# Constant rows of k by DMA, and the feed-forward's output bias by one-row matmuls

**Profiler page.** The page is one execution under the profiler, slowest core; times in us unless marked ns, Lnnn a source line. Parts: engine busy times, 40 slices in busy tenths (PEclk is TensorE's granted clock), DMA queues, the critical chain, the costliest instruction groups (busy, mean ns, idle before and its releaser), DMA issues. The chain is left out here.

```text
span 631.1 us, 5340 instructions; the slowest of 8 cores (626.2 to 631.1 us)
## 1 busy us (share of the span) xinstructions
PE 470.2 (75%) x1774; PEld 166.7 (26%) x1788; DVE 531.1 (84%) x478; ACT 279.4 (44%) x421; POOL 281.4 (45%) x184
## 2 busy tenths in 40 slices
PE   1492589999999999857847776667577667677777
PEld 0250012222222222433412322222122222222533
DVE  5964978899889872577699999999999999999565
ACT  1130047778778789224463433343334422221042
POOL 5632190003202000052277587655866998552061
PEclk9996559999999999969778798999979998988959
DMA  8127664220220000000089000000000000000002
GB/s 225 27 63 180 174 153 103 69 66 8 67 68 9 15 20 17 1 0 0 3 248 293 0 1 0 0 1 0 1 1 0 0 0 1 1 0 0 1 0 66
DMA packets 25563, 29.68 MB, mean 47 GB/s; under 512 B 7888, under 2 KB 21104, under 8 KB 25152
## 3 DMA queue, kind: packets, MB, share of 16 engines
q1 hardware_dynamic: 25536, 29.35, 17.3%
HBM read 21.99 MB, written 5.41 MB: 43 GB/s over the span
## 5 line engine op out<-in xcount | busy, mean ns | idle before, releaser
L1073 POOL TENSOR_TENSOR scan_in<-scan_dtx,scan_b 128x1024 f32<-128x1024 f32 x63 | 167.6, 2672 | 64.2 <-DVE scan_h L1141 58.6
L527 DVE TENSOR_REDUCE attn_maxima<-attn_p 128x1 f32<-128x1024 f32 x128 | 150.0, 1218 | 27.0 <-PE attn_p L691 24.8
L613 ACT ACTIVATE attn_probs<-attn_p 128x512 f32<-128x512 f32 x256 | 132.6, 622 | 66.8 <-PE attn_p L703 52.6
L1339 PE MATMUL scan_y_sum<-scan_hc,const_ident 128*128 128x512 f32 x256 | 140.8, 677 | 1.1 <-DVE y L1157 1.1
L1141 DVE TENSOR_TENSOR_SCAN scan_h<-scan_decay_odd,scan_in 128x1024 f32<-128x1024 f32 x32 | 101.7, 3180 | 0.4
L1327 PE MATMUL scan_c_wide<-scan_c,const_pick 48*128 48x512 bf16 x128 | 26.3, 407 | 81.8 <-DVE scan_hc L1150 77.5
L1244 ACT ACTIVATE scan_decay_odd<-y,const_a 128x1024 f32<-128x1024 f32 x32 | 36.8, 1149 | 94.1 <-DVE scan_h L1141 94.1
L1150 DVE TENSOR_TENSOR scan_hc<-scan_h,scan_c_wide 128x1024 f32<-128x1024 f32 x64 | 76.2, 1191 | 0.5 <-PE scan_c_wide L1327 0.5
L1141 DVE TENSOR_TENSOR_SCAN scan_h<-scan_decay,scan_in 128x1024 f32<-128x1024 f32 x32 | 72.9, 2277 | 0.1
L689 PE MATMUL attn_p<-attn_k,attn_q_lo 64*128 64x512 bf16 x128 | 55.1, 432 | 22.7 <-DVE attn_maxima L527 11.1
L717 PE MATMUL attn_p<-attn_probs,attn_v 128*32 128x512 f32 x512 | 69.1, 612 | 0.9 <-ACT attn_probs L613 0.8
(11 more groups left out here) (170 smaller groups left out, 569.1 us busy)
## 6 DMA issues: line engine op xcount, KB each, us to landing
scan_b<-b_rows SPq DMA_DIRECT2D x3, 2048.0 KB, 17.9
qk_parts<-attn_parts SPq DMA_DIRECT2D x16, 256.0 KB
attn_q_lo<-qk_parts SPq DMA_DIRECT2D x24, 128.0 KB, 3.0
attn_q_hi<-qk_parts SPq DMA_DIRECT2D x24, 128.0 KB, 3.8
attn_k<-qk_parts SPq DMA_DIRECT2D x24, 128.0 KB, 5.8
scan_b<-b_rows SPq DMA_DIRECT2D x4, 512.0 KB, 5.8
const_x<-x SPq DMA_DIRECT2D x2, 512.0 KB, 6.0
out<-const_x SPq DMA_DIRECT2D x4, 256.0 KB, 2.2
```

Of the source, the lines that this page charges most:

```text
L527: nc.vector.tensor_reduce(maxima[i][:, c:c + 1], psM[m % 2][:, :], AX.X, ALU.max, negate=True)\
L613: nc.scalar.activation(probs[s % 2][:, h, :], psT[BANK[GH * s + h]], ACT.Exp, scale=SCALE)\
L1073: nc.gpsimd.tensor_tensor(ins[:, n % NU, :], dtx[:, d % NDX, :], bb[:, s, :], ALU.mult).then_inc(in_ready, 1)
L1339: nc.tensor.matmul(psY[:, cols], const.ident[:, :], hc[:, n % NGB, cols], start=s == 0, stop=s == NS - 1).then_inc(summed, 1)
```

**Old kernel.**

| | us |
|---|---|
| median of 3 runs | 633.55 (630.87 to 656.4) |
| profiled execution, its own time | 632.86 |
| its span, slowest core | 631.1 |
| spans of the eight cores | 626.2 to 631.1 |
| busy: VectorE | 531.1 (84%) |
| busy: TensorE, matmuls | 470.2 (75%) |
| busy: GpSimd | 281.4 (45%) |
| busy: ScalarE | 279.4 (44%) |

**Computes.**

```python
x = x + attention(layernorm(x))        # 16 heads of 16, low-rank k and v, softmax
x = x + ffn(layernorm(x))
x = x + selective_scan(layernorm(x))   # 512 channels, 16 states
x = x + ffn(layernorm(x))

def ffn(x):                            # D = 256, M = 64, INNER = 16
    s = einsum('btd,dm->btm', x, Win) + bin_
    h = relu(s[..., None] * W1 + b1)
    g = einsum('btmh,mh->btm', h, W2) + b2
    return einsum('btm,md->btd', g, Wout) + bout
```

**Change tried.** Two memsets of GpSimd on k go. In their place GpSimd fills a block of 32 x 512 ones at the start, and SyncE issues two DMAs ahead of the constant loads that write it to the rows of k that are read (3 rows of the first half of the keys, 32 rows of the second), for all 16 heads. The output bias is loaded as one row, not as 128. The four additions of GpSimd in each feed-forward go; TensorE instead multiplies a row of 128 ones with the bias row, once for each of the eight output tiles, and the output products are accumulated on top. Six of these matmuls stand ahead of the pile, and two behind its first matmul, since their bank holds s until ScalarE has read it.

```diff
--- before.py
+++ after.py
@@ -143,7 +143,8 @@
         self.w1, self.b1, self.w2 = (sb(n, [P, INNER]) for n in ("w1", "b1", "w2"))
         self.w2_diag = sb("w2_diag", [P, len(PE_WEIGHS), P])
         self.wout = [sb(f"wout{h}", [P, D]) for h in range(2)]
-        self.bout = sb("bout", [P, D])
+        self.bout = sb("bout", [1, D])
+        self.ones = sb("ones", [1, P])
 
         self.x_w, self.dt_w = sb("x_w", [P, CB, DI]), sb("dt_w", [P, CB, DI])
         self.bc_w = sb("bc_w", [P, CB, 2 * NS])
@@ -161,7 +162,7 @@
             (self.wo, "woT"), (self.win, "win"), (self.x_w, "x_wT"), (self.dt_w, "dt_wT"), (self.bc_w, "bc_wT"),
             (self.conv_w, "conv_w"), (self.a, "a_log"), (self.out_w, "out_wT"))]
         pairs += [(t[:, :], w[n]) for t, n in ((self.dt_b, "dt_b"), (self.conv_b, "conv_b"), (self.skip, "d_skip"))]
-        pairs.append((self.bout[:, :], w["bout"].rearrange("(o c) -> o c", o=1).to_broadcast([P, D])))
+        pairs.append((self.bout[:, :], w["bout"].rearrange("(o c) -> o c", o=1)))
         for h in range(2):
             rows = slice(h * M, (h + 1) * M)
             pairs += [(t[rows, :], w[n]) for t, n in ((self.w1, "w1"), (self.b1, "b1"), (self.w2, "w2"),
@@ -229,6 +230,7 @@
         q_lo = [st.sb(f"q_lo{g}", [LO_ROWS, GH, HALF], BF16) for g in range(NG)]
         q_hi = st.sb("q_hi", [P, NG, GH, HALF], BF16)
         k = st.sb("k", [P, NG, GH, T], BF16)
+        edge = st.sb("edge", [32, HALF], BF16)
         maxima = [st.sb(f"maxima{i}", [P, 32]) for i in range(2)]
         maxT = [st.sb(f"maxT{i}", [P, 32]) for i in range(2)]
         max_rest = st.sb("max_rest", [P, 32])
@@ -248,7 +250,7 @@
         ident_ready = st.sem("ident_ready")
         pads_ready = st.sem("pads_ready")
         q_edges_ready = st.sem("q_edges_ready")
-        k_edges_ready = st.sem("k_edges_ready")
+        edge_ready, k_edges_loaded = st.sem("edge_ready"), st.sem("k_edges_loaded")
         v_ones_ready = st.sem("v_ones_ready")
         turned = st.sem("turned")
         turned_copied = st.sem("turned_copied")
@@ -299,6 +301,11 @@
             sp.dma_start(wkvaT[:, :, :], w["wkv_aT"].rearrange("(a p) c -> p a c", p=P)).then_inc(weights, 16)
             sp.wait_ge(pads_ready, 1)
             sp.dma_start(wvbT[LAT:P, :], w["wv_bT"]).then_inc(weights, 16)
+            sp.wait_ge(edge_ready, 1)
+            for first, rows, cols in ((MAIN + REST, LO_ROWS - MAIN - REST, KEYS[0]), (HI_MAX, MAIN - HI_MAX, KEYS[1])):
+                sp.dma_start(k[first:first + rows, :, :, cols].rearrange("p g h t -> p (g h) t"),
+                             edge[0:rows, :].unsqueeze(1).to_broadcast([rows, NG * GH, HALF]))\
+                    .then_inc(k_edges_loaded, 16)
             const.load(sp, w, const_loaded)
 
             def store_part(n, slot, stored):
@@ -347,7 +354,7 @@
                 sp.dma_start(q_hi[HI_MAX:HI_MAX + 3, group_of(j), :, :], source).then_inc(max_loaded[j % 2], 16)
 
             sp.wait_ge(q_edges_ready, 1)
-            sp.wait_ge(k_edges_ready, 2)
+            sp.wait_ge(k_edges_loaded, 16 * 2)
 
             for f in range(CB):
                 nq, nk = both = (2 * f, 2 * f + 1)
@@ -391,6 +398,8 @@
 
         @block.gpsimd
         def _(pool):
+            nc.gpsimd.memset(edge[:, :], 1.0).then_inc(edge_ready, 1)
+            nc.gpsimd.memset(const.ones[:, :], 1.0)
             for h in range(2):
                 nc.gpsimd.memset(const.wout[h][:, :], 0.0)
             nc.gpsimd.memset(wvbT[:, :], 0.0)
@@ -402,12 +411,6 @@
                                     base=0, pattern=[[-1, P]], channel_multiplier=1).then_inc(ident_ready, 1)
             for h in range(2):
                 norm.roots(nc, pool, h)
-
-            pool.wait_ge(norm.rstd_ready, 2)
-            nc.gpsimd.memset(k[MAIN + REST:P, :, :, 0:HALF], 1.0).then_inc(k_edges_ready, 1)
-            pool.wait_ge(k_edges_ready, 1)
-            nc.gpsimd.memset(k[HI_MAX:MAIN, :, :, HALF:T], 1.0).then_inc(k_edges_ready, 1)
-            pool.wait_ge(k_edges_ready, 2)
 
             for n in range(len(QK)):
 
@@ -772,7 +775,6 @@
         copied_last = st.sem("copied_last")
         units_ready = st.sem("units_ready")
         s_ready = st.sem("s_ready")
-        biased = st.sem("biased")
         relu_ready = st.sem("relu_ready")
         summed = st.sem("summed")
         piled = st.sem("piled")
@@ -810,12 +812,6 @@
             norm.setup(nc)
             for h in range(2):
                 norm.roots(nc, pool, h)
-            for n in range(4):
-
-                pool.wait_ge(norm.xn_ready, 2 * (n + 1))
-                tiles = x[:, 2 * n:2 * n + 2, :]
-                nc.gpsimd.tensor_tensor(tiles, tiles, const.bout[:, :].unsqueeze(1).to_broadcast([P, 2, D]),
-                                        ALU.add).then_inc(biased, 1)
             for n in range(len(POOL_MAKES)):
                 make_unit(nc.gpsimd, pool, POOL_MAKES, n)
 
@@ -862,7 +858,6 @@
             dve.wait_ge(piled, len(PILE))
             nc.vector.tensor_tensor(g[:, :], g[:, :], psG, ALU.add).then_inc(summed, 1)
             for n in range(4):
-                dve.wait_ge(biased, n + 1)
                 dve.wait_ge(out_ready, n + 1)
                 tiles = x[:, 2 * n:2 * n + 2, :]
                 nc.vector.tensor_tensor(tiles, tiles, two_tiles(psOut[n // 2], n % 2), ALU.add).then_inc(x_ready, 1)
@@ -917,7 +912,18 @@
                     mm = nc.tensor.matmul(psU[h * M:(h + 1) * M, 0:HALF], const.win[:, c, :],
                                           xnT[:, c, h * HALF:(h + 1) * HALF], start=c == 0, stop=c == CB - 1)
             mm.then_inc(units_ready, 1)
+            def bias(n, t):
+                nc.tensor.matmul(psOut[n][:, t * D:(t + 1) * D], const.ones[:, :], const.bout[:, :],
+                                 start=t % 2 == 0, stop=False)
+
+            pe.wait_ge(added, 4)
+            for n, t in ((1, 0), (1, 1), (1, 2), (1, 3), (0, 2), (0, 3)):
+                bias(n, t)
             for n, j in enumerate(PILE):
+                if n == 1:
+                    pe.wait_ge(s_ready, 1)
+                    for t in range(2):
+                        bias(0, t)
                 if j in PE_WEIGHS:
                     pe.wait_ge(relu_ready, j + 1)
                     weight, terms = const.w2_diag[:, PE_WEIGHS.index(j), :], hidden[j % RELUS]
@@ -926,13 +932,11 @@
                     pe.wait_ge(unit_made[units], units.index(j) + 1)
                     weight, terms = const.ident[:, :], made[units][units.index(j) % MADE]
                 nc.tensor.matmul(psG, weight, terms[:, :], start=n == 0, stop=n == len(PILE) - 1).then_inc(piled, 1)
-            pe.wait_ge(s_ready, 1)
-            pe.wait_ge(added, 4)
             pe.wait_ge(summed, len(DVE_SUMS) + 1)
             for n in range(2):
                 for t in range(HT):
                     mm = nc.tensor.matmul(psOut[n][:, t * D:(t + 1) * D], g[:, t * P:(t + 1) * P],
-                                          const.wout[n][:, :], start=True, stop=True)
+                                          const.wout[n][:, :], start=False, stop=t % 2 == 1)
                     if t % 2 == 1:
                         mm.then_inc(out_ready, 1)
 
```

**Forecast.** In both touched stretches, the opening and the feed-forwards, the path was taken to run through VectorE. The terms were 633.55 - 12.5 - 5.0 + 0.5 + 2.5 = 619.0 us; the prediction was 618.8 us, range 615.0 to 623.0.

**After the run.** The edit saved 1.6% of the run time.

The changed kernel takes 622.19 us (median of 10 runs, 619.69 to 624.54) against 632.83 us (median of 10 runs) of the kernel before. The ratio is 0.9836, 95% interval 0.9816 to 0.9857: 10.6 us less, or 10.4 us by the ratio. The profiled execution took 619.69 us, the fastest of the ten, with a slowest core of 617.9 us.

A forecast was written before the change was run, and what follows sets the result against it.

The forecast's parts named there:

- one term that was far too small: Both feed-forwards: the eight one-row bias products lose 0.5 us in the first and about 2.5 us in the second.
- forecast 12.5 us: Opening: without GpSimd's fills VectorE gives back 13.4 us; less transposes and SyncE's hold of the store, gain 12.5 us.
- took off 0.5 us: Opening: the two new DMAs ahead of SyncE's constant loads may hold the first store by about 0.5 us.
- 2.5 us each: Each feed-forward: second scaling falls from 4.23 to about 1.38 us; with overlap of the transposes 2.5 us gained, 5.0 in all.
- a gap of 1.62: Feed-forward, ahead of the pile: TensorE idles only 1.62 us, against 2.8 us for six one-row products.
- -12.5, -5.0 and +3.0: Whole kernel: opening gains 12.5 us, feed-forwards gain 5.0, bias products lose 0.5 in the first and 2.5 in the second.
- The strongest way to the other side: DMAs hold back constant loads and stores, giving back 12.5 us; bias products at half clock in both feed-forwards: 632 us.

**Why the prediction was right in its sum and wrong in one of its terms.**

The prediction was 618.8 us with a range of 615.0 to 623.0; the kernel took 622.19 us, near its upper end, 10.6 us less than before where 14.8 were forecast (the terms of the forecast add up to 619.0). By the ratio, 0.9836, that is faster by less than 2%, which had been given a chance of 0.27, against 0.72 for more than 2%. The sum came out within the range because one term that was far too small met others that were somewhat too small on the side of the gain.

**The main cause of the gain.** Before, GpSimd filled rows of k with two memsets of 6.92 and 6.95 us while VectorE scaled the second half of the normalised input, and the four scalings took 14.74 us in place of 1.38. With the fills gone, the first row maximum comes 12.8 us earlier (56.98 to 44.16 us, mean of eight cores), and nearly all of the gain is there. That VectorE was held by the fills, and that the loss was not a wait for the rows themselves, was shown by putting two equal fills back into rows that nobody waits for: the four scalings took 14.73 us again and the first row maximum came at 56.5 us. DMA did not hold the scalings: in the changed kernel the constant loads and the new copies run at the same time, and the scalings take 1.38 us. The prediction said that VectorE was held and not working, and forecast 12.5 us; both came true, though the 12.5 us are the sum of two misses that nearly cancel (next paragraph). The Trainium skill, page Advanced Engine Details and Errata, section VectorE Performance Modes, says that VectorE's second SBUF port is shared with GpSimd, so that GpSimd's instructions and VectorE's two-port instructions block each other. The trace shows such blocking, with 14.7 us against 1.4; in which mode the scalings ran no view of the profile tells.

**SyncE behind the new DMAs.** The prediction let the first part be ready some 13 us earlier and took off 0.5 us, since SyncE might still be issuing constant loads then. On the mean of the eight cores ScalarE began that part 14.1 us earlier (37.63 to 23.52 us): 13.2 us up to TensorE's first product behind the transposes, and 0.9 us more in the products that follow, which took less time than before. Against it stands SyncE: its last constant load goes out 2.9 us later than before (23.14 to 26.04 us), and the first store, which began 1.1 us behind the start of ScalarE's part before, began 3.2 us behind it after. So SyncE holds the store by 2.1 us and not by 0.5. About 1 us of this reaches the path: the first load of a part back into SBUF comes 13.1 us earlier, where GpSimd's work on the parts comes 14.2 us earlier. The new DMAs are cheap here, but not free.

**The feed-forward's norm.** Without the bias additions on GpSimd the second four scalings take 1.38 us in place of 4.23. The stretch from the first scaling to ScalarE's read of s, the feed-forward's first product, fell by 3.5 us in the first feed-forward and 3.9 us in the second. The forecast was 2.5 us each, a third too low. Up to the first product of s the gain is 2.6 us in both, as forecast. The rest lies in the products of s: from the first of them to ScalarE's read took 3.66 and 4.00 us before and 2.76 and 2.71 after, with a mean granted clock of 0.61 and 0.54 before and 0.90 after. The prediction had left the clock out here as well, this time to its own disadvantage.

**The price of the one-row products: the step that failed.** The prediction priced the eight products by their own length and by the gaps of the pile, 0.5 us in the first feed-forward and 2.5 us in the second, where the clock had been low already. The 0.5 us do not follow from its own figures: 2.8 us for six products less a gap of 1.62, and 0.9 us for the other two, make 2.1, and half of that is 1.0. Measured as the growth of the stretch from ScalarE's read of s to VectorE's addition of the pile (s to g), the products cost 4.1 us and 3.6 us. Their own length is not the reason: with the same eight products over 128 rows in place of one the stretch from s to g takes 11.45 us, 0.34 us more than the 11.11 us without any bias product. With one row it takes 15.2 us in the first feed-forward and 15.0 in the second. The rest, 3.7 and 3.5 us, is TensorE's clock. In the slowest core the granted clock went to 0.50 (1.2 GHz) from 268 us on, right behind 3.1 us of one-row products, though TensorE was busy all the time, and came back at 278 us; a pair of pile instructions took 2.08 us there in place of 1.02. With 128 rows the clock stayed at 1.00 through the whole pile in the second feed-forward of every core, and without bias products as well. Over two traces each, it fell to 0.50 in 31 of 32 stretches with one row and in none of 32 with 128 rows; whether the rows or the values in them matter was not tried apart. The prediction had read the low clock of the second feed-forward from the trace and taken it as a state of that place, which would stay. That trace was the slowest core's: there s to g took 12.76 us before, but 11.1 to 11.2 us on the seven others. The clock followed what TensorE had done before, and not the place. The prediction left no room for new matmuls that bring the clock down. The Trainium skill, page TensorE: Matmul & The Clock Gate, section What's actually happening, says that the clock depends on how busy the array has been recently. By that rule a TensorE that is busy without a gap would have kept its clock; here the profile counted it as busy for every one of the 2.00 us of a stretch and the clock fell. So the profile's busy time and what the clock goes by are not the same, for products with one row.

**The sum.** With the terms as measured (mean of the cores, opening -12.8, first scaling to s -7.3 and s to g +7.7 in both feed-forwards together, attention and scan 0.0 together) the mean core ends 12.7 us earlier in the profiled executions, 12.4 us by the terms. The forecast had -12.5, -5.0 and +3.0. The time goes by the slowest core. In 11 recorded executions of the changed kernel the mean of the eight cores was 616.5 us and the slowest core 620.5 us on average, 4.0 us apart; in the one execution of the kernel before whose cores are known they are 628.3 and 631.1 us, 2.8 us apart. The stretch from s to g, which lies between 11.1 and 12.8 us on the cores before, lies between 13.7 and 17.0 us after, since the low clock lasts longer on some cores than on others. That this spread is what widens the distance was not tried by itself.

**What each part is worth.** With the rows of k by DMA alone, the ratio was 0.9777 (0.9745 to 0.9809). With the whole change and 128 rows in the bias product it was 0.9708 (0.9689 to 0.9727), 5.2 us less on the same chip. With the whole change as it was made it is 0.9836 (0.9816 to 0.9857), measured on another occasion. So the bias on TensorE is a gain of about 5 us over the additions on GpSimd if it fills the rows. With one row the traces show it given back: each feed-forward wins 3.7 us ahead of s and loses 3.8 behind it. The two forms were not timed beside each other.

**The strongest way to the other side** was named as DMAs that hold back the stores and bias products at half clock in both feed-forwards. Of the first half about 1 us happened, and not 12.5. The second half did happen, in the pile behind them more than in the products themselves.

**What to carry to other kernels.**

When a small VectorE operation lasts as long as a GpSimd fill beside it, the fill is what to move, and a DMA from a block of constants does it without holding VectorE. Look at what else stands in that DMA queue: here the store behind it came 2.1 us late. A product with few rows isn't priced by its columns alone: look at the granted clock in the stretch behind it, and if it falls, fill the rows (here values of 1/128 over 128 rows, for the same sum). A clock read from one stage of the trace before is no constant of that place; it follows what TensorE did ahead of it, and the change may change that.

**What the runs showed of the hardware.**

- Two GpSimd memsets of 32 x 8192 bf16 took 6.92 and 6.95 us and held one VectorE operation each: of the four scalings that took 14.74 us, the longest took 7.09 us and the shortest about 0.4 us.
- Twelve fp32 matmul instructions with one row of contraction took 3.10 us at a granted clock of 0.91 to 0.94, and were followed by a fall of the granted clock from 0.94 to 0.50 that lasted about 10 us on the slowest core, with TensorE busy throughout. The same instructions with 128 rows were followed by no fall: in the second feed-forward the clock stayed at 1.00 on every core.
- Over two traces each, the granted clock fell to 0.50 between s and g in 31 of 32 stretches with one-row products and in none of 32 with 128 rows. With the eight products left out it fell in 2 of 16, both on cores at 0.81.
- Two DMAs that copied a block of 32 x 512 ones into 35 rows of k took SyncE 1.67 us to issue; the last constant load behind them went out 2.9 us later than before on the mean of the cores.
